# A transformer block in which one norm tile per attention group is prepared at the side and kept in DRAM

**Trace summary.** The page is one execution under the profiler, slowest core; times in us unless marked ns, Lnnn a source line. Parts: engine busy times, 40 slices in busy tenths (PEclk is TensorE's granted clock), DMA queues, the critical chain, the costliest instruction groups (busy, mean ns, idle before and its releaser), DMA issues.

```text
span 1543.9 us, 26976 instructions
## 1 busy us (share of the span) xinstructions
PE 1493.1 (97%) x7561; PEld 1234.7 (80%) x7561; DVE 1112.7 (72%) x1844; ACT 827.7 (54%) x2195; POOL 867.6 (56%) x892
## 2 busy tenths in 40 slices
PE   6899999999999999988999999999999999988998
PEld 2478888888888888866788888888888888867887
DVE  5677777877777778787787878686868777775432
ACT  3565555556555655555565555565656565554331
POOL 1356565655565656576765656555565656674422
PEclk9999999999999999999999999999999999999999
DMA  8210100101010101022310102020201011120001
GB/s 286 62 49 21 48 20 29 39 28 41 27 41 27 41 27 41 7 75 62 103 42 23 46 0 61 7 61 7 61 7 49 19 48 34 50 90 32 28 28 55
DMA packets 75082, 70.27 MB, mean 46 GB/s; under 512 B 4888, under 2 KB 54048, under 8 KB 75040
## 3 DMA queue, kind: packets, MB, share of 16 engines
q1 hardware_dynamic: 73328, 65.55, 13.7%
q10 hardware_dynamic: 1072, 2.10, 0.4%
q0 software_dynamic: 640, 2.10, 0.4%
HBM read 63.45 MB, written 6.29 MB: 45 GB/s over the span
## 4 chain that ended last, share of the span: by engine, by line
PE 82%; issue 5%; DVE 5%; POOL 4%; ACT 2%; DMA 1%; POOLq 0%; DVEq 0%; ACTq 0%; SPq 0%
PE pP L281 10%; PE pP L283 10%; PE pP L282 10%; PE pOp L281 7%; PE pOp L283 7%; PE pOp L282 7%; PE pS L283 4%; PE pS L282 4%; PE pAv L281 4%; PE pS L281 4%; PE pAv L282 3%; PE pAv L283 3%; PE pTr L291 3%; ACT rA L697 1%; PE pXx L370 1%
## 5 line engine op out<-in xcount | busy, mean ns | idle before, releaser
L1249 POOL TENSOR_SCALAR_AFFINE_SELECT pm<-pT 128x512 fp32r<-128x512 f32 x480 | 390.1, 845 | 475.3 <-DVE pT L874 475.2
L281 PE MATMUL pP<-hT,wp 128*128 128x512 f32 x768 | 312.8, 407 | 2.4 <-ACT rB L646 1.6
L283 PE MATMUL pP<-hT,wp 128*128 128x512 f32 x768 | 301.3, 392 | 0.0
L282 PE MATMUL pP<-hT,wp 128*128 128x512 f32 x768 | 300.2, 391 | 0.0
L1262 POOL TENSOR_TENSOR rB<-rB,tab 128x512 f32<-128x512 f32 x160 | 223.9, 1412 | 33.0 <-ACT rB L646 33.0
L623 ACT CAST oT<-pAv 128x512 fp32r<-128x512 f32 x128 | 74.8, 584 | 301.4 <-PE pAv L283 301.4
L635 ACT ACTIVATE pr<-pS,nb 128x128 f32<-128x128 f32 x512 | 181.5, 372 | 67.7 <-DVE nb L894 67.7
L281 PE MATMUL pOp<-wos,oT 128*128 128x512 f32 x512 | 203.6, 398 | 9.4 <-DVE oT L869 8.1
L904 DVE TENSOR_TENSOR rA<-pP,tab 128x512 f32<-128x512 f32 x160 | 109.9, 688 | 132.3 <-ACT rB L646 132.3
L282 PE MATMUL pOp<-wos,oT 128*128 128x512 f32 x512 | 202.2, 395 | 0.0
L283 PE MATMUL pOp<-wos,oT 128*128 128x512 f32 x512 | 202.0, 395 | 0.0
(11 more groups left out here) (175 smaller groups left out, 3039.3 us busy)
## 6 DMA issues: line engine op xcount, KB each, us to landing
st<-in_L_attn_wq_dram SPq DMA_DIRECT2D x64, 256.0 KB, 3.7
st<-in_L_attn_wo_dram SPq DMA_DIRECT2D x64, 256.0 KB, 2.8
xin<-in_L_attn_x_dram SPq DMA_DIRECT2D x32, 256.0 KB, 3.1
st<-in_L_attn_wk_dram SPq DMA_DIRECT2D x16, 256.0 KB, 2.7
wm<-in_L_wmod_dram SPq DMA_DIRECT2D x4, 1024.0 KB, 8.3
st<-in_L_attn_wv_dram SPq DMA_DIRECT2D x16, 256.0 KB, 2.7
out_dram<-st SPq DMA_DIRECT2D x16, 256.0 KB, 2.0
st<-in_L_ffn_w_dram SPq DMA_DIRECT2D x12, 256.0 KB, 3.1
```

The lines of the kernel that those rows point to most:

```text
L281: nc.tensor.matmul(o, hi_l, hi_r, start=start, stop=False, skip_group_check=True)
L282: nc.tensor.matmul(o, hi_l, lo_r, start=False, stop=False, skip_group_check=True)
L283: return nc.tensor.matmul(o, lo_l, hi_r, start=False, stop=stop, skip_group_check=True)
L1249: last = nc.gpsimd.affine_select(out=pm[:, own, part], in_=pT[:, part], compare_op=op, fill=0.0, base=0, pattern=[[0, G], [sign, P]], chan ...
```

**Timings so far.**

- median of 3 runs: 1545.46 us (1545.19 to 1546.64)
- profiled execution: 1545.48 us, span 1543.9 us
- TensorE busy: 1493.1 us (97%)
- VectorE / ScalarE / GpSimd busy: 72% / 54% / 56%
- TensorE in 570 to 660 us, ordinary groups: 89.98 of 90 us busy, granted clock 1.00
- chain that ended last: TensorE 82%, issue 5%, VectorE 5%, GpSimd 4%, ScalarE 2%, DMA 1%

**Computes.**

```
mod = (_silu(c) @ wmod).reshape(2, 6, 1, -1)
sa, ca, ga, sb, cb, gb = (mod[:, i] for i in range(6))
ga, gb = (sign(g) * maximum(abs(g), 0.25) for g in (ga, gb))
h = _layernorm(x) * (1 + ca) + sa
x = x + ga * attention(h, wq, wk, wv, wo)    # 32 query heads, 8 key heads, window 128, head size 128
h = _layernorm(x) * (1 + cb) + sb
x12 = h @ w12.T + b12;  x1, x2 = split(x12)
x = x + gb * ((silu(x1) * x2) @ w3.T + b3)
```

**Change tried.** In every group one tile of 128 tokens is normed, transposed, scaled and split beside the attention work: in batch 0 a tile of batch 1's input, in batch 1 a tile of batch 0's feed-forward input, read from the spilled residual x1. Its high and low parts go to a DRAM tensor. At the turn, hT is loaded from there instead of being made there, and the turn runs the ordinary jobs of a group. The first eight tiles of the feed-forward input are loaded too. The side tile's buffers lie over two thirds of bc (gates and biases), which is put into DRAM before and loaded again before the feed-forward part's end.

```diff
+        hx = over("hx", "bc", 4096, [P, D], F32)
+        hm = over("hm", "bc", 6144, [P, D], F32)
+        hs = over("hs", "bc", 8192, [P, 2, KT, P], F32R)
+        h_dram = [nc.dram_tensor(f"h_dram{i}", (P, 2, KT, SEQ), F32, kind="Internal").ap() for i in range(B)]
+        g_dram = nc.dram_tensor("g_dram", (1, 2 * B * D), F32, kind="Internal").ap()
...
 # TensorE
+            def side_transpose(f):
+                f.wait(h_norm, 1, 1)
+                f.wait(j_done, PER_J, JB + 6)
+                for k in range(KT):
+                    last = nc.tensor.transpose(pXx[:, k * P:(k + 1) * P], hx[:, k * P:(k + 1) * P], ident[:])
+                last.then_inc(h_tr, 1)
...
             def slot_late(f, u, b):
                 js, second = u // NT, u % NT >= CH
+                if u == 5:
+                    side_transpose(f)
+                if u % NT == 7:
+                    f.wait(h_act, 1, 1)
...
-                for u in range(CH, NT):
                     def jobs():
-                        if b == 0:
-                            for name in TURN_NOW[u]:
-                                if name in (9, 10):
-                                    ln_transpose(name)
-                                    continue
...
+                        if b == 0 or u < CH:
+                            if u == CH:
+                                pe.wait_ge(h_ld[0], 16)
+                            slot_jobs(f, u, b)
...
 # ScalarE, after step u == 6
+            def side_act(f, b):
+                kind, of = (0, 1) if b == 0 else (2, 0)
+                f.wait(h_tr, 1, 1)
+                f.wait(h_store, 16, 16)
+                for k in range(KT):
+                    last = nc.scalar.activation(hm[:, k * P:(k + 1) * P], pXx[:, k * P:(k + 1) * P], ACT.Identity,
+                                                bias=modT[:, kind, k, of:of + 1], scale=modT[:, kind + 1, k, of:of + 1])
+                last.then_inc(h_act, 1)
+                f.wait(h_act, 1, 1)
+                nc.scalar.copy(hs[:, 0], hm[:].rearrange("p (k t) -> p k t", k=KT)).then_inc(h_hi, 1)
...
 # VectorE
+            def side_stats(f):
+                f.wait(h_in, 16, 16)
+                f.stand()
+                nc.vector.bn_stats(hstat[:], hx[:]).then_inc(h_stat, 1)
+                f.wait(h_stat, 2, 1)
+                f.stand()
+                nc.vector.bn_aggr(hmv[:, 0:2], hstat[:]).then_inc(h_stat, 1)
+                f.wait(h_stat, 2, 2)
+                nc.vector.tensor_scalar(hmv[:, 2:3], hmv[:, 1:2], EPS, None, ALU.add).then_inc(h_var, 1)
+            def side_apply(f):
+                f.wait(h_rstd, 1, 1)
+                nc.vector.tensor_scalar(hx[:], hx[:], hmv[:, 0:1], hmv[:, 3:4], ALU.subtract, ALU.mult
+                                        ).then_inc(h_norm, 1)
+            def side_lo(f):
+                f.wait(h_hi, 1, 1)
+                nc.vector.tensor_tensor(hs[:, 1], hm[:].rearrange("p (k t) -> p k t", k=KT), hs[:, 0], ALU.subtract
+                                        ).then_inc(h_lo, 1)
...
                 jobs(lambda: recip(f, u))
+                if u == 4:
+                    side_stats(f)
                 if split and u in (3, 4, 5):
                     splits(f, u)
                 if prev2:
                     b2 = b if u >= 2 else b - 1
                     add_y(f, u - 2, b2)
+                if u == 4:
+                    side_apply(f)
+                if u == 6:
+                    side_lo(f)
                 late()
...
 # GpSimd, at the end of unit_step
+                if u == 4:
+                    side_rstd(f)
...
 # SyncE
+            def load_side(f, b, t):
+                f.wait(h_store, 16, 16)
+                f.stand()
+                if b == 1:
+                    f.wait(s_zero, 1, 0)
+                    f.stand()
+                src = x[1, bass.ds(t * P, P), :] if b == 0 else x1_spill[bass.ds(t * P, P), :]
+                sp.dma_start(hx[:], src).then_inc(h_in, 16)
+            def store_side(f, b, t):
+                f.wait(h_lo, 1, 1)
+                f.stand()
+                sp.dma_start(h_dram[b][:, :, :, bass.ds(t * P, P)], hs[:].bitcast(F32)).then_inc(h_store, 16)
+            def load_h(dst, b, ch, tiles):
+                at = slice(tiles[0] * P, (tiles[-1] + 1) * P)
+                sp.wait_ge(h_store, 16 * (b * NKV + tiles[-1] + 2))
+                sp.dma_start(dst.bitcast(F32), h_dram[b][:, :, :, at]).then_inc(h_ld[ch], 16)
...
                     load_wo(f, s - s0)
+                    load_side(f, b, s - s0)
                     load_proj(f, s - s0 + 1, 10)
+                    store_side(f, b, s - s0)
...
                 if b == 0:
+                    sp.wait_ge(j_pe, JB + PER_J * (NKV - 1))
+                    load_h(hT[:, :, :, 0:CT], 0, 0, (0, 1, 2, 3))
...
+                    sp.wait_ge(j_pe, JB + PER_J * (NKV - 1) + 6)
+                    load_h(hT[:, :, :, CT:CT + 3 * P], 0, 1, (4, 5, 6))
+                    load_x(12), load_x(13)
+                    store_side(f, 0, NKV - 1)
+                    load_h(hT[:, :, :, CT + 3 * P:SEQ], 0, 1, (7,))
...
 # the feed-forward part on TensorE
             pe.wait_ge(u_exp, PER_U * STEPS)
+            ff_up(0)
             out_proj(fl, -2)
-            ff_up(0)
             p_times_v(fl, -1, 1)
...
             ff_up(1, last_unit)
-            ln_transpose(20)
-            ln_transpose(21)
             ff_up(2)
-            ln_transpose(22)
-            ln_transpose(23)
             ff_up(3)
...
 # SyncE, after the twelve weight loads
+            store_side(Frame(sp, STEPS - 1), 1, NKV - 1)
+            sp.wait_ge(u_scores, PER_U * STEPS)
+            load_h(qT[1][:], 1, 1, (4, 5, 6, 7))
+            sp.dma_start(bc[:, 1:3].rearrange("p g b d -> p (g b d)"), g_dram.broadcast_to([P, 2 * B * D])
+                         ).then_inc(g_in, 16)
```

More of the change, by code:

```diff
@@ L109, in adaln_block @@
         tab = sbr("tab", [P, 2, SEQ], F32)
-        bc = sb("bc", [P, 3, B, D], F32)
+        bc = sbr("bc", [P, 3, B, D], F32)
         st = sb("st", [P, 5, 512], F32)
@@ L127, in adaln_block @@
         stat = sb("stat", [P, 2, 6], F32)
+        hstat = sb("hstat", [P, 6], F32)
+        hmv = sb("hmv", [P, 4], F32)
         mv = sb("mv", [P, 2, 4], F32)
@@ L175, in adaln_block @@
         l_stat, l_var, l_rstd, l_norm, l_hi = (sem(n) for n in ("l_stat", "l_var", "l_rstd", "l_norm", "l_hi"))
+        h_in, h_stat, h_var, h_rstd, h_norm, h_tr, h_act, h_hi, h_lo, h_store = (sem(n) for n in (
+            "h_in", "h_stat", "h_var", "h_rstd", "h_norm", "h_tr", "h_act", "h_hi", "h_lo", "h_store"))
+        h_ld = [sem(f"h_ld{i}") for i in range(2)]
+        g_in = sem("g_in")
         s_gated, s_fin, s_zero = sem("s_gated"), sem("s_fin"), sem("s_zero")
@@ L206, in adaln_block @@
         PER_J, PER_U, PER_W, PER_R, PER_V = 12, NT, 10, 10, 2
-        def jbase(b):
-            return 14 + 8 * b
+        JB = 14
         def batch_of(s0):
@@ L215, in adaln_block @@
         LN0, LN_TILES = 14, 8
[L216 to L222, removed]
+        FFN_JOB = JB + PER_J * STEPS - 6
+        xseq = [("ln", t) for t in range(NT)] + [("fin", t) for t in range(B * NT)]
         xpos = {e: i for i, e in enumerate(xseq)}
@@ L242, in ln_job @@
                 return 6 + L
[L243 to L247, removed]
+            return FFN_JOB + 12 + L - NT
         def ln_src(L):
-            if L < 16:
+            if L < NT:
                 return xin[:, xpos[("ln", L)] % 2, :]
-            return x1_tile(L - 16)
+            return x1_tile(L)
         def x1_tile(t):
@@ L262, in ln_dst @@
         def ln_dst(L, part):
[L263 to L266, removed]
+            if L < NT:
+                return hT[:, part, :, L * P:(L + 1) * P]
+            return qT[(L // 4) % 2][:, part, :, (L % 4) * P:(L % 4 + 1) * P]
         def weight_pieces(u):
@@ L297, in scores @@
                 t = u % NT
[L299 to L302, removed]
+                f.wait(j_done, PER_J, JB - 1 + (6 if t >= CH else 0) + PER_J * (u // NT))
                 f.wait(u_exp, PER_U, u)
@@ L318, in p_times_v @@
                 f.wait(u_mask, PER_U, u + 1)
-                f.wait(j_done, PER_J, jbase(b) + (6 if t >= CH else 0) + PER_J * (u // NT))
+                f.wait(j_done, PER_J, JB + (6 if t >= CH else 0) + PER_J * (u // NT))
                 for own in ((1, 0) if t else (0,)):
@@ L356, in project @@
                 last.then_inc(j_pe, 1)
[L358 to L363, removed]
             def turn_v(f, j):
@@ L374, in ln_transpose @@
                 j = ln_job(L)
[L375 to L381, removed]
+                r = SLOT["Q3"] + 1 if L == 4 else 0
                 bank_free(Frame(pe, 0), 0, j, r)
@@ L432, in unit_step, with weight_pair @@
                 late()
+            def weight_pair(u, i):
+                if u < NT - 1:
+                    weight_transpose(4 * (u - CH) + i)
             def mod_row(r):
@@ L502, in first_jobs @@
                     if u == 0:
```

(205 more changed lines are left out.)

83 lines of the change are left out of this document (14 added, 69 removed).

**After the run.** Faster: a run takes 1.7% less time than it did.

The changed kernel takes 1518.67 us (median of 4 runs, 1517.68 to 1520.32), beside 1545.33 us for the kernel before: ratio 0.9828, 95% interval 0.9811 to 0.9845, or 26.7 us less. The forecast was 11.5 us less. The profiled execution took 1520.32 us.

A forecast was written before the change was run, and what follows sets the result against it. TensorE was taken to bound the kernel nearly everywhere, except at the turn and the feed-forward start. The terms summed as 1545.5 - 34 + 22 = 1533.5, stated as 1534 us, range 1512 to 1555.

The forecast's parts named there:

- the turn between the batches: Turn from batch 0 to batch 1: made an ordinary group with hT loaded from DRAM, 20 of 23 us expected back.
- all sixteen sets: Norm transposes: sixteen sets leave the two stretches and sixteen come into the groups, which was counted as even.
- VectorE's wait in each group: Every group: VectorE stands for GpSimd's power, merges late, and TensorE waits some 1.4 us, 22 us over sixteen groups.
- The forecast's three inputs: Side tile's norm: rope products end 2.7 us into a like step, power takes 0.71 us more, scaling 1.44 us.
- If VectorE's delay is hidden, it is 1512: Case for the groups: VectorE's delay costs TensorE nothing, and the kernel takes 1512 us.
- The mechanism itself: Each group: merge begins about 5 us into TensorE's step, moving the oT low half from 583.73 to about 587.1.
- The feed-forward start: Where the feed-forward part starts: norm tiles leave, the last softmax chain stays, 14 of 16.7 us expected back.
- the DMA's share: Work added in the groups: the DMA's share, like ScalarE's, should hide; no cost was put on it.

**Why the prediction was right in direction and wrong in size.**

**The main cause of the gain, as forecast: the turn between the batches.** In the turn, the last four steps of batch 0's last group, the input of batch 1 had been loaded, normed and transposed while TensorE stood idle for part of the time. Now it is loaded ready-made. That group shrank from 110.9 to 83.2 us, 27.7 us less between equal marks of the traces; TensorE's idle time went from 16.3 to 1.3 us and its granted clock from 0.93 to 1.00. With only this half of the change, and the feed-forward part in its old order, the kernel took 1521.3 us, which is 24.5 us less than before, of the 26.7 that the whole change gave. The prediction read 23 us of idle time and clock there and counted on 20. Nearly all of the 23 came back, and with them up to 5.2 us that the eight sets of norm transposes had taken in that stretch. The prediction had set all sixteen sets off against the sixteen new ones; each new one adds 0.35 us to the step that it now stands in.

**The step that failed: VectorE's wait in each group.** VectorE norms the side tile (the tile that each group now prepares) before it does the merge, with which the softmax of the next step begins, and the oT low half, an input of that step's output projection. The prediction said that VectorE would stand for GpSimd's power, begin the next merge 5 us into TensorE's step, and make TensorE wait 1.4 us in every group, 22 us in all. (By its own figures, 587.1 - 585.42, it is 1.7 us, or 27 us in all.) What was measured is 0.27 us: step 5 of a group takes 9.26 us, and 8.99 with the side norm left out. The forecast's three inputs were each taken from the wrong place.

- The step. It read slack and order from step 3 of a group, in which VectorE starts its merge 1.6 us in. The step that follows the side tile's norm, step 5, comes after two weight splits, and there the merge already began 3.25 us in before the change. GpSimd's power takes 1.01 us there, more than the 0.71 forecast, but it is ready 0.7 us before VectorE has done its splits and the sum into y, so that no wait was there to add.
- The scaling. It was taken at 1.44 us, the mean of the turn, where it ran beside GpSimd. In an ordinary group GpSimd stands idle at that point, and the scaling takes 0.53 us (median of 16).
- The splits. They run faster once they start later: 2.33 us instead of 3.28, since less of GpSimd's rope products is left to run beside them. The Trainium skill, in "SBUF — State Buffer", section "Who interferes with whom", states that a VectorE instruction with two SBUF inputs contends with a GpSimd instruction that reads SBUF. These lengths agree with that.

So the merge moved by 0.63 us and not by 3.4. The oT low half was done 0.71 us ahead of the output projection before, and 0.22 us ahead after. The same 0.22 us lay between the two in a run where TensorE did wait for that half, so the slack of before is just used up. Leaving the side norm out gave back 5.3 us in all; that is the price of what had been put at 22 us. The prediction had named the way out itself ("If VectorE's delay is hidden, it is 1512") but had no row of the step that would have decided it.

**The mechanism itself was right.** When two more statistics of 0.6 us each held VectorE in 14 of the groups, so that the merge began 5.05 us into the step, as forecast, TensorE waited 1.06 to 1.22 us for the oT low half in each of them, the step grew by 1.19 us, and the kernel took 1536.6 us, 17.9 more. The changed kernel sits at the edge of that slack.

**The feed-forward start gave 7.6 us instead of 14.** The prediction said that only the last softmax chain would be left there, and that the DMA's share would hide. The chain is there, with a 3.4 us wait. But the new 2 MB load of feed-forward tiles is issued on the same queue 0.04 us ahead of three weight pieces, and TensorE waits 6.3 us for one of them and then runs at a granted clock of 0.53 for 4.6 us: a step of 8 us took 16.6. With that load issued behind the weights the kernel took 1512.7 us, 6.0 less, and the wait was gone. The stretch then gave back 240.5 - 225.9 = 14.6 us, close to the 14 forecast, though a wait of 1.2 us for VectorE's oT low half came to light in it: the wait forecast for every group, in the one place where VectorE scales the side tile beside GpSimd (1.61 us) and TensorE's step is short. The Trainium skill, in "DMA: Bandwidth & Descriptors", section "Queues, rings and completion order", states that on each DMA engine descriptors are consumed in ring order. The piece that TensorE waited for took 12.31 us from issue to landing, against a median of 3.1 us for such pieces before the change, which agrees with that.

The terms together, forecast and measured: turn -20 and -25.2 (with the first group behind it -26.7), feed-forward start -14 and -7.6, ordinary groups +22 and +10.8 (3.4 in the first, 3.7 in each batch's next six). That the first two errors nearly cancel is luck; the miss is the third. Of the 10.8 us, the 13 sets of transposes make some 13 x 0.35 = 4.6, VectorE's lateness some 13 x 0.27 = 3.5, and the first group the rest, some 2.7: its second step ran at a granted clock of 0.79 instead of 1.00, 8.21 us instead of 6.63. Up to the first step 2.1 us less was measured, which the prediction did not speak of. Why the clock fell in the first group, and why the stretch up to the first step became shorter, no run took apart; without the side norm the one traced execution had the full clock in that step, and it was the shortest of five.

**What to carry to other kernels.**

Price an insertion at the very step where it lands: read there when the engine is free, which of its instructions run beside another engine's, and how far ahead of its reader the result is. A stall that is forecast from a neighbouring step can be wrong by its whole size. A transition that interleaves several engines costs its idle time and the clock behind it, and both came back here when it was made an ordinary iteration. When a large load is put on a queue, look at what is issued right behind it.

**What the runs showed of the hardware.**

- Two splits of 128x512 on VectorE take 3.27 to 3.28 us where they start with GpSimd's rope products, and 2.33 us where they start 1.4 us after them; GpSimd's two products take 2.98 us in the first case and 2.55 in the second. Four splits of the same size with GpSimd idle took 2.50 us in the kernel before, so two take some 1.25 us alone, and two rope products take 2.54 us with no split beside them. One after the other that would be an estimated 3.8 us; started together, the two pairs took 3.54 us from the first start to the last end. Little was gained by the overlap.
- The first output product after TensorE was released late lasts 0.49 us instead of 0.39, and the next starts 0.33 us behind it instead of 0.23 (367.18 and 367.51, against 364.45 and 364.68): here a stop cost about 0.1 us beyond the wait.
